# An eight-core transformer kernel: part of the first layer's query layout by DMA, and one operation of the row maxima by a reduction

## The chip, the cores and the metric

The kernel runs on the 8 cores of one Trainium2 chip, each core with its own copy of the program. Cores 0 to 3 are one die, cores 4 to 7 the other. The metric is the time on the device, in microseconds (us), of the slowest core.

Each core has engines that run side by side, each with its own queue of instructions, and wait for one another only by semaphores: TensorE (PE; its weight loads are shown apart as PEld), VectorE (DVE), ScalarE (ACT), GpSimd (POOL) and SyncE (SP), which here only issues DMAs. An engine runs its instructions in the order in which they are written, so an instruction that waits holds everything behind it.

## The reference

A batch of 2 goes through four layers of width 128. The first (L0) is attention with 16 heads of 8, RMS norms and a rotary position, and a gated MLP; the second (L1) causal attention and a GELU MLP; the third (L2) grouped attention with 4 key heads; the fourth (L3) has no attention. What the change touches is in L0:

```
q = rmsnorm(q, q_norm_w)            # over each head's 8 values
k = rmsnorm(k, k_norm_w)
q, k = apply_rope3d(q, k, positions)
attn = softmax(einsum('bnhd,bmhd->bhnm', q, k) * D ** -0.5)
o    = einsum('bhnm,bmhd->bnhd', attn, v)
x    = x + g_msa * (o @ proj_w.T + proj_b)
```

## The kernel before

**Who does what.** Cores 0 to 3 work on the first batch element, cores 4 to 7 on the second. Each computes L0 and L1 for all 512 tokens, four tiles of 128, and the last two layers for its own tile alone.

**Layout of q and k.** A head has only 8 values, but a product of float32 quality is wanted from bf16 operands. So q and k are split into three bf16 parts (high, middle, low: `parts`, made by the stages "split" and "mid"), and each head gets a block of 64 rows in which 6 slots of 8 rows hold one part each (`Q_SLOTS`, `K_SLOTS`), such that one product over 64 rows sums the part products that matter. The 16 heads are 2 halves e of 8 places; half e uses partitions 64e to 64e+63 of `qx` and `kx`, with the slots' rows from `SLOT0[e]` on. The stage "rep" makes this layout: for a unit of four places of one query tile, TensorE multiplies selection matrices `lay_q` with `parts` (12 matmuls of 128x128, line 1268) and ScalarE evicts the bank into `qx` (line 742, 128x512). In L0 q has 8 such units, two for each query tile; k has 8 units of one place (3 matmuls of 128x512, evicted by line 740).

**Attention.** A job is one query tile of one layer (`JOBS`); L0's jobs are 0 to 3. For each of a job's 16 heads TensorE makes the scores with keys along the columns (`smax`, line 1099, 128x512, three banks) and VectorE reduces them to the negated row maximum (`nmax`, line 907). After 8 heads the stage "max_parts" splits the 8 maxima into a bf16 high part (line 918) and a low part (line 919), TensorE transposes them (line 1111), ScalarE copies the result to `max_rows` (line 710) and SP sends it by DMA into four spare rows of `qx` (line 575). There the product for the transposed scores (`st`, line 1128) subtracts the maximum by itself. A tick is one such tile of four heads by 128 keys: `st`, the exponential on ScalarE (`probs`, line 693) and the product with the values (`o_acc`, line 1148). L0 has 16 ticks a job. While TensorE works on the ticks of job j, VectorE is at the maxima of job j+1.

**GpSimd.** Once the first maxima are split (semaphore `nmax_ready`) it scales the output and MLP weights of all four layers by the gates (`gated`, lines 616, 619 and 623) and adds the gated biases to `x` (line 631): 25 TENSOR_TENSOR instructions in a row. It also applies the rotary turn (lines 653 to 659), takes the reciprocal roots of the norms (line 640) and masks L1's diagonal tiles (line 669).

**Order.** Nothing is scheduled at run time. Tables give each stage a point in one common plan (`START_AT`, `REP_START`, `MAX_AT`, `TICK_AT`, `CHAIN_AT`, `REP_AT`), `ORDER` sorts the stages by point, and every engine runs its share of them in that order. `HEAT` adds matmuls without a result behind some stages, from the end of L1 on (line 1188). A chain (`CHAINS`) is a group of tiles taken from the attention of one layer to the q, k and v of the next.

## Time and profile before

| | us |
|---|---|
| median of 3 runs | 243.09 (242.7 to 243.26) |
| the profiled execution's own time | 242.99 |
| span of its slowest core (7), first to last instruction | 241.2 |
| spans of its eight cores | 238.9 to 241.2 |
| busy on core 7: TensorE / VectorE / ScalarE / GpSimd | 201.1 / 153.0 / 140.4 / 45.9 |
| VectorE, row maxima, line 907 | 77.9 in 144 instructions |
| TensorE, `lay_q` matmuls, line 1268, all layers | 14.9 in 192 |
| VectorE, high part of the maxima, line 918 | 18 instructions: 156 / 167 / 7005 ns shortest, median, longest |
| VectorE, low part of the maxima, line 919 | 18 instructions: 166 / 166 / 552 ns |
| TensorE from 176 to 212 us | busy 30.5, granted clock 1.00 throughout |

So 1.8 us of the time lie outside the span. All rows are of core 7 where no other is named. A group of instructions is given with its line, engine and operation, output and inputs; "idle before" names what released the engine. Busy times of TensorE overlap, as one matmul starts before the one ahead has ended. PEclk is the clock that TensorE was granted: 1.00 is 2.4 GHz, 0.50 is 1.2 GHz, and the mean over a stretch lies between.

### The profile page before, as it was taken

The page shows a single profiled execution, that of the slowest core. Times are in us where ns is not written, and L with a number is a line of the kernel's source. Part 1 is how long each engine was busy: PE and PEld are TensorE (multiplying, and loading weights), DVE is VectorE, ACT ScalarE, POOL GpSimd, SP SyncE. Part 2 cuts the span into 40 slices and gives each one's busy share as a digit, 9 for nine tenths or more (in the row PEclk, how much of TensorE's full clock was granted, in tenths as well). Part 3 has the DMA queues.
Part 4 walks back from the last instruction along what each step waited for, and adds up shares of the span by engine and source line. Part 5 has one row for each costly group of instructions (what it writes and reads, how often), then busy time and mean ns, then how long its engine had stood idle before and what let it go on. Part 6 is the DMA issues. An engine that isn't in the chain of part 4 may idle for free.

```text
span 241.2 us, 6280 instructions; the slowest of 8 cores (238.9 to 241.2 us)
## 1 busy us (share of the span) xinstructions
PE 201.1 (83%) x2467; PEld 137.3 (57%) x2467; DVE 153.0 (63%) x392; ACT 140.4 (58%) x292; POOL 45.9 (19%) x96
## 2 busy tenths in 40 slices
PE   0769999189999899799699879999987879997764
PEld 0569545056675566477477657666646755443642
DVE  4787679988978878444757796686334548800231
ACT  5583756147878665765235466769866551287231
POOL 3572007900000101100105022141331100000111
PEclk9995799959999999999959999999999999999999
DMA  4999200000000000000000000000000000000000
GB/s 88 113 375 299 69 0 3 3 1 3 3 3 3 0 3 3 3 3 0 3 1 3 1 3 3 3 3 3 3 0 3 0 0 3 1 5 0 0 4 11
DMA packets 6463, 6.21 MB, mean 26 GB/s; under 512 B 1741, under 2 KB 5410, under 8 KB 6434
## 3 DMA queue, kind: packets, MB, share of 16 engines
q1 hardware_dynamic: 6434, 5.81, 9.1%
q8 instruction: 20, 0.33, 0.5%
q14 instruction: 9, 0.07, 0.1%
HBM read 5.67 MB, written 0.07 MB: 24 GB/s over the span
## 4 chain that ended last, share of the span: by engine, by line
PE 60%; DVE 17%; ACT 8%; issue 5%; DMA 4%; POOL 2%; SPq 2%; DVEq 0%; ACTq 0%; POOLq 0%
PE o_acc L1148 11%; PE spare L1268 9%; PE smax L1099 8%; PE st L1128 7%; DVE nmax L907 6%; DMA wada<-in_wada 4%; PE spare L1315 4%; DVE nmax_parts L918 3%; PE spare L1279 3%; PE st L1188 3%; PE spare L1081 2%; PE smax L1166 2%; ACT probs L693 2%; PE spare L1195 2%; PE spare L1215 2%
## 5 line engine op out<-in xcount | busy, mean ns | idle before, releaser
L907 DVE TENSOR_REDUCE nmax<-smax 128x1 f32<-128x512 f32 (+3 forms) x144 | 77.9, 595 | 17.2 <-PE smax L1099 8.7
L693 ACT ACTIVATE probs<-st 128x512 f32<-128x512 f32 x120 | 65.1, 595 | 15.6 <-PE st L1128 10.3
L1099 PE MATMUL smax<-kx,qx 64*128 64x512 bf16 (+3 forms) x144 | 39.7, 363 | 3.9 <-DVE nmax L907 2.3
L1148 PE MATMUL o_acc<-probs,vx 128*9 128x128 f32 x960 | 39.3, 280 | 0.7 <-POOL probs L669 0.5
L1128 PE MATMUL st<-qx,kx 64*128 64x128 bf16 x416 | 32.8, 225 | 0.7 <-ACT probs L693 0.3
L640 POOL TENSOR_TENSOR rstd<-ve,minus_half 128x1 f32<-128x1 f32 (+1 forms) x17 | 10.4, 609 | 119.7 <-DVE ve L875 77.6
L1148 PEld LDWEIGHTS o_acc<-probs,vx 128*9 128x9 f32 x960 | 19.9, 91 | 11.1 <-issue 2.7
L1128 PEld LDWEIGHTS st<-qx,kx 64*128 64x128 bf16 x416 | 21.4, 97 | 5.6 <-ACT probs L693 2.0
L1099 PEld LDWEIGHTS smax<-kx,qx 64*128 64x128 bf16 x144 | 11.7, 94 | 19.6 <-DVE nmax L907 7.5
L1188 PE MATMUL st<-lay_k,ident 128*128 128x256 bf16 x133 | 19.8, 273 | 0.0
L886 DVE TENSOR_TENSOR x<-spare,x 128x128 f32<-128x128 f32 (+1 forms) x16 | 5.2, 324 | 20.6 <-PE spare L1315 14.2
L740 ACT ACTIVATE kx<-spare,edge 128x512 bf16<-128x512 f32 (+1 forms) x19 | 12.5, 666 | 9.7 <-PE spare L1268 9.6
L1268 PE MATMUL spare<-parts,lay_k 128*128 128x128 bf16 (+2 forms) x114 | 16.3, 278 | 1.7 <-DVE parts L1026 0.7
L669 POOL TENSOR_SCALAR_AFFINE_SELECT probs<-probs 128x512 f32<-128x512 f32 x16 | 10.0, 646 | 39.0 <-ACT probs L693 39.0
L1268 PE MATMUL spare<-parts,lay_q 128*128 128x128 bf16 (+1 forms) x192 | 14.9, 226 | 0.5 <-ACT kx L740 0.4
L742 ACT ACTIVATE qx<-spare 128x512 bf16<-128x512 f32 x13 | 7.8, 598 | 12.2 <-PE spare L1268 12.1
L761 ACT ACTIVATE hT<-spare,mod_shift,mod_scale 128x128 f32<-128x128 f32 (+1 forms) x17 | 8.4, 499 | 10.2 <-PE spare L1215 10.1
L1188 PEld LDWEIGHTS st<-lay_k,ident 128*128 128x128 bf16 x133 | 12.5, 99 | 2.6 <-issue 1.6
L1268 PEld LDWEIGHTS spare<-parts,lay_q 128*128 128x128 bf16 x192 | 11.8, 98 | 3.6 <-ACT kx L740 1.7
L1104 PE MATMUL smax<-mask_h,ident_h 64*128 64x128 bf16 x128 | 13.3, 226 | 0.0
L1268 PEld LDWEIGHTS spare<-parts,lay_k 128*128 128x128 bf16 x114 | 8.6, 100 | 7.4 <-issue 2.1
L1111 PE MATMUL spare<-ident,nmax_parts 128*16 128x128 bf16 x18 | 4.1, 227 | 9.7 <-DVE nmax_parts L919 8.4
(138 smaller groups left out, 293.3 us busy)
## 6 DMA issues: line engine op xcount, KB each, us to landing
wada<-in_wada SPq DMA_DIRECT2D x3, 384.0 KB, 10.3
row<-in_row_vecs SPq DMA_DIRECT2D x1, 896.0 KB, 9.8
wqkv<-in_wqkv SPq DMA_DIRECT2D x3, 192.0 KB, 9.5
wup<-in_wup SPq DMA_DIRECT2D x2, 256.0 KB, 6.6
wdown<-in_wdown SPq DMA_DIRECT2D x2, 256.0 KB, 8.4
wup<-in_wup SPq DMA_DIRECT2D x1, 341.0 KB
qx<-max_rows SPq DMA_DIRECT2D x18, 4.0 KB
x<-in_x SPq DMA_DIRECT2D x2, 128.0 KB, 3.1
```

The costliest lines, as they stand in the source:

```text
L640: pool.tensor_tensor(rstd[m % 2][:, 0:n], ve[m % 2][:, 0:n], minus_half[:, 0:n], ALU.pow).then_inc(rstd_ready, 1)
L669: pool.affine_select(out=here, in_=here, compare_op=ALU.is_ge, fill=0.0, base=0, pattern=[[0, R], [1, 128]], channel_multiplier=-1).then_i ...
L693: nc.scalar.activation(probs[:, v % PROB_SLOTS, :], st[v % ST_BANKS][:, :], ACT.Exp, scale=SCALE).then_inc(exp_done, 1)
L740: last = nc.scalar.activation(into, here, ACT.Identity, bias=edge[:, :])
L907: nc.vector.tensor_reduce(nmax[:, n % NMAX_SLOTS, c:c + 1], smax[i % MAX_BANKS][:, 0:max_keys(j)], AX.X, ALU.max, negate=True).then_inc(sm ...
L1099: last = mm(smax[i % MAX_BANKS][:, 0:n], qx[l % 2][rows_, h % PLACES, q_slice(j)], kx[l % 2][rows_, k_place(l, h), 0:n], start=True, stop= ...
L1104: last = mm(smax[i % MAX_BANKS][:, n - 128:n], ident_h[rows_, plane, :], mask_h[rows_, plane, :], start=False, stop=i2 == 1)
L1128: last = mm(st[v % ST_BANKS][:, 128 * r:128 * r + 128], kx[l % 2][rows_, p, 128 * kt:128 * kt + 128], qx[l % 2][rows_, p, q_slice(j)], sta ...
L1148: last = mm(o_acc[VW * r:VW * r + HD + 1, 128 * g:128 * g + 128], vx[l % 2][:, H * kt + R * g + r, :], probs[:, v % PROB_SLOTS, 128 * r:12 ...
L1188: mm(st[v % ST_BANKS][:, 0:256], ident16[:, :], lay["k"][:, 0, 0:2, :].rearrange("k p m -> k (p m)"), start=True, stop=True)
L1268: last = mm(bank(*s)[:, n * a:n * a + n], lay[side][:, part, p if l < 2 or side == "q" else R * p, :], parts[m % 2][:, part, src:src + n], ...
L1315: last = mm(bank(*s)[:, D * t:D * t + D], hidden[m % 2][0:k, i, 128 * t:128 * t + 128], wdown[l][0:k, i, :], start=i == 0, stop=i == HID_T ...
```

## The change

1. Of L0's 8 q units, the 6 for query tiles 1 to 3 are no longer made by "rep". The new stage "lay" copies them from the three bf16 parts to their rows in `qx0` by 12 DMAs on SP's queue, one for each half and slot. They wait for GpSimd's zeroing of that part of `qx0` (`blank`) and for the low part of q. TensorE waits once for all 12 (`laid`), ahead of the first score product of tile 1.
2. For a DMA to be able to read a part this way, the columns of q and k are put in the order (half, dim, place) in L0: the last step of the norm ("qk_unit") writes to `squares` in that order with two instructions a side in place of one in place, and the selection matrices are built for that order.
3. The high part of the maxima is made by tensor_reduce over an axis of one element; the low part stays a tensor_tensor.
4. The tables of the plan are new.

```
+                if s[0] == "lay":
+                    m, l, side, e, k = s[1:]
+                    if s == FIRST_LAY:
+                        sp.wait_ge(blank, 1)
+                        sp.wait_ge(lo_ready, SPLITS[(m, l)] + 1)
+                    for slot in range(3 * k, 3 * k + 3):
+                        r = HD * (SLOT0[e] + slot)
+                        sp.dma_start(qx[0][r:r + HD, :, 128:N],
+                                     parts[1][HALF * e:HALF * e + HALF, Q_SLOTS[slot], 128:N]).then_inc(laid, 16)
...
+            pool.memset(qx[0][:, :, 128:N].bitcast(f32), 0.0).then_inc(blank, 1)
...
-                    link(nc.vector.tensor_tensor(hi, found, found, ALU.max))
+                    alone = nmax[:, n % NMAX_SLOTS, :].rearrange("p (e r a) -> p e r a", e=2, a=1)
+                    link(nc.vector.tensor_reduce(hi, alone, AX.X, ALU.max))
                     nc.vector.tensor_tensor(lo, found, hi, ALU.subtract).then_inc(nmax_ready, 1)
...
-                    heads = rows[i][:, :].rearrange("p (t d h) -> p t d h", d=HD, h=H)
-                    nc.vector.tensor_tensor(heads, heads, rs.to_broadcast([128, TT, HD, H]), ALU.mult).then_inc(qk_ready, 1)
+                    for e in range(2):
+                        last = nc.vector.tensor_tensor(into[:, :, :, e, :], heads[:, :, :, e, :], wide[:, :, :, e, :], ALU.mult)
+                    last.then_inc(qk_ready, 1)
...
+                        if l == 0 and side == "q" and t > 0:
+                            if "laid" not in known:
+                                known.add("laid")
+                                pe.wait_ge(laid, 16 * LAY_DMAS)
+                            continue
...
-    ('hT', 7, 2, 0): 4, ('split', 7, 2): 4, ('v', 7, 2): 4, ('rep', 7, 2, 'k', 0): 6, ('rep', 7, 2, 'q', 0): 4,
+    ('hT', 7, 2, 0): 4, ('split', 7, 2): 4, ('v', 7, 2): 4, ('rep', 7, 2, 'k', 0): 2, ('rep', 7, 2, 'q', 0): 6,
```

Line numbers after the change are some 10 to 35 higher: 1268 becomes 1301, 1099 becomes 1132, 918 and 919 become 941 and 942.

TensorE at the head of attention, from the second gate product on. `parts0` is k, `parts1` is q; each row of `lay_q` is one unit. Before:

```order
L1268 MATMUL spare0<-parts0,lay_k 128x512 x3
L1268 MATMUL spare1<-parts0,lay_k 128x512 x3
L1268 MATMUL spare0<-parts1,lay_q 128x128 x12
L1268 MATMUL spare1<-parts0,lay_k 128x512 x3
L1268 MATMUL spare0<-parts0,lay_k 128x512 x3
L1268 MATMUL spare1<-parts1,lay_q 128x128 x12
L1099 MATMUL smax0<-kx0,qx0 128x512
```

Now:

```order
L1301 MATMUL spare0<-parts0,lay_k 128x512 x3
L1301 MATMUL spare1<-parts0,lay_k 128x512 x3
L1301 MATMUL spare0<-parts0,lay_k 128x512 x3
L1301 MATMUL spare1<-parts1,lay_q 128x128 x12
L1301 MATMUL spare0<-parts0,lay_k 128x512 x3
L1301 MATMUL spare1<-parts1,lay_q 128x128 x12
L1132 MATMUL smax0<-kx0,qx0 128x512
```

The same six units stand ahead of the first score product; the third k unit has changed places with the first q unit.

VectorE, where the maxima of job 0's second eight heads end and those of job 1 begin. Before:

```order
L907 TENSOR_REDUCE nmax<-smax2 128x1
L907 TENSOR_REDUCE nmax<-smax0 128x1
L918 TENSOR_TENSOR nmax_parts<-nmax 128x2x4
L919 TENSOR_TENSOR nmax_parts<-nmax,nmax_parts 128x2x4
L907 TENSOR_REDUCE nmax<-smax1 128x1
```

Now:

```order
L929 TENSOR_REDUCE nmax<-smax2 128x1
L929 TENSOR_REDUCE nmax<-smax0 128x1
L941 TENSOR_REDUCE nmax_parts<-nmax 128x2x4
L942 TENSOR_TENSOR nmax_parts<-nmax,nmax_parts 128x2x4
L929 TENSOR_REDUCE nmax<-smax1 128x1
```

The place is the same; the operation of the high part is another, that of the low part is not.

TensorE in the ticks of job 1, behind the fold of job 0 (`o_sb`). Before:

```order
L1195 MATMUL spare1<-ident,o_sb 128x128 x4
L1099 MATMUL smax2<-kx0,qx0 128x512
L1128 MATMUL st0<-qx0,kx0 128x128 x4
L1099 MATMUL smax0<-kx0,qx0 128x512
L1128 MATMUL st1<-qx0,kx0 128x128 x4
L1148 MATMUL o_acc<-probs,vx0 9x128 x8
L1111 MATMUL spare0<-ident16,nmax_parts 16x128
L1268 MATMUL spare1<-parts1,lay_q 128x128 x12
L1099 MATMUL smax1<-kx0,qx0 128x512
L1128 MATMUL st0<-qx0,kx0 128x128 x4
```

Now:

```order
L1132 MATMUL smax0<-kx0,qx0 128x512
L1161 MATMUL st1<-qx0,kx0 128x128 x4
L1181 MATMUL o_acc<-probs,vx0 9x128 x8
L1144 MATMUL spare0<-ident16,nmax_parts 16x128
L1228 MATMUL spare1<-ident,o_sb 128x128 x4
L1132 MATMUL smax1<-kx0,qx0 128x512
L1161 MATMUL st0<-qx0,kx0 128x128 x4
```

The fold has moved behind the transpose of the maxima, and the q unit is gone. The other q units of tiles 1 to 3 are gone in the same way: one among the maxima of job 0, one ahead of tick 2, one ahead of tick 10, two together ahead of tick 22. On GpSimd the same 25 instructions stand in a row, with the first addition to `x` behind L0's weights in place of behind L1's. On SP the 12 new DMAs stand behind all weight loads and ahead of the first `max_rows`. From the attention of L1 on, units and stages change places by one or two rows, and the matmuls without a result go from 133 to 126.

## Rows read from the trace of the kernel before

**Rows 1.** Timeline, 36 to 52 us: start, length, engine, line, operation, count, idle before.
```profile
37.92 0.45 POOL L616 TENSOR_TENSOR wout<-wout,gates 128x128 f32<-128x128 f32 x1 [18.12 <-DVE nmax_parts L919]
37.92 3.87 DVE L907 TENSOR_REDUCE nmax<-smax 128x1 f32<-128x512 f32 x6
...
38.46 11.86 SPq L575 DMA_DIRECT2D qx<-max_rows  x2
...
40.32 0.24 PEld L1128 LDWEIGHTS st<-qx,kx 64*128 64x128 bf16 x7 [0.16 <-DMA qx<-max_rows]
...
41.64 0.39 PE L1099 MATMUL smax<-kx,qx 64*128 64x512 bf16 x1
...
41.82 7.00 DVE L918 TENSOR_TENSOR nmax_parts<-nmax 128x8 bf16<-128x8 f32 x1
...
47.94 0.87 POOL L623 TENSOR_TENSOR bias_g<-row,gates 128x128 f32<-128x128 f32 x2
...
49.08 0.27 PE L1111 MATMUL spare<-ident,nmax_parts 128*16 128x128 bf16 x1 [6.24 <-DVE nmax_parts L919]
```

**Rows 2.** Busy time by stretch: length, then PE, PEld, DVE, ACT, POOL, granted clock, DMA.
```profile
49.00:55.00 6.00, 5.92 (x82) 3.76 (x83) 4.90 (x9) 3.53 (x7) 0.00 (x0) 0.53 0.00 1
55.00:60.00 5.00, 4.92 (x104) 3.42 (x105) 4.12 (x9) 3.87 (x8) 0.00 (x0) 1.00 0.02 4
60.00:73.00 13.00, 12.83 (x250) 9.12 (x242) 10.78 (x22) 10.68 (x22) 0.00 (x0) 1.00 0.01 3
...
120.00:124.00 4.00, 4.00 (x24) 2.75 (x23) 2.56 (x9) 1.00 (x3) 0.20 (x1) 0.50 0.00 0
```

**Rows 3.** Timeline, 115.3 to 116.4 us.
```profile
115.68 0.45 POOL L631 TENSOR_TENSOR x<-x,bias_g 128x128 f32<-128x128 f32 x1 [4.71 <-DVE xn L964]
115.84 0.32 DVE L919 TENSOR_TENSOR nmax_parts<-nmax,nmax_parts 128x8 bf16<-128x8 f32 x1
```

**Rows 4.** Timeline, 141.5 to 143.8 us.
```profile
141.96 1.37 POOL L669 TENSOR_SCALAR_AFFINE_SELECT probs<-probs 128x512 f32<-128x512 f32 x2 [9.25 <-ACT probs L693]
142.17 0.59 DVE L918 TENSOR_TENSOR nmax_parts<-nmax 128x8 bf16<-128x8 f32 x1
142.80 0.55 DVE L919 TENSOR_TENSOR nmax_parts<-nmax,nmax_parts 128x8 bf16<-128x8 f32 x1
```

**Rows 5.** Timeline, the rotary turn of q.
```profile
16.98 0.51 POOL L654 TENSOR_TENSOR turned<-rows,sines 128x192 f32<-128x192 f32 x1
...
17.14 0.50 DVE L1006 TENSOR_TENSOR newton<-qk_rs 128x128 f32<-128x128 f32 x1
17.45 0.56 POOL L655 TENSOR_TENSOR turned<-rows,sines 128x192 f32<-128x192 f32 x1
```

**Rows 6.** The chain that ended last, in order of time, its `lay_q` pieces after 50 us.
```profile
56.06 0.78 PE spare L1268 x12
...
62.97 0.78 PE spare L1268 x12
...
67.67 1.45 PE spare L1268 x24
```

**Rows 7.** Who waited for whom, VectorE, 55 to 73 us: total, times, longest.
```profile
DVE nmax L907 <- PE smax L1099: 2.5, 3, 1.1
```

**Rows 8.** Timeline, three places in the first 37 us.
```profile
1.56 0.74 POOL L590 MEMSET lay_k<- 128x768 f32 x1
...
4.46 0.71 POOL L640 TENSOR_TENSOR rstd<-ve,minus_half 128x2 f32<-128x2 f32 x1 [2.16 <-DVE ve L872]
...
25.28 1.48 DVE L1026 TENSOR_TENSOR parts<-rest,parts 128x512 bf16<-128x512 f32 x2
```

**Rows 9.** Instructions of tile `max_rows`, its DMAs: shortest, median and longest issue, ns.
```profile
L575 SPq DMA_DIRECT2D qx<-max_rows x18: 625/626/757, 38.5 to 212.4; - x18
```

**Rows 10.** Spans and mean granted clock of the cores, two of one die.
```profile
core 4: 239.2 us, clock 0.979
core 5: 241.1 us, clock 0.950
```

More of the change, by code:

```diff
@@ L236, in make_plan @@
         put(at + 2 * n + 2 + FOLD_LAG[j], "fold", j)
+    for m, at in LAY_AT.items():
+        units = [("q", e, k) for e in range(2) for k in range(2)]
+        for at_unit, unit in zip(at, units, strict=True):
+            put(at_unit, "lay", m, NEXT[m], *unit)
     for m, at in CHAIN_AT.items():
@@ L283 @@
 LAST_REP = {s[1]: s for s in ORDER if s[0] == "rep"}
+FIRST_LAY = next(s for s in ORDER if s[0] == "lay")
 def order(name):
@@ L1244, in stage @@
                         for t in range(TT):
-                            last = nc.tensor.transpose(bank(*s)[:, 128 * t:128 * t + 128], rows[m][:, 128 * t:128 * t + 128],
+                            last = nc.tensor.transpose(bank(*s)[:, 128 * t:128 * t + 128], squares[m][:, 128 * t:128 * t + 128],
                                                        ident[:, :])
@@ L1328 @@
     f = np.ascontiguousarray
-    turned = np.arange(D).reshape(H, HD).T.reshape(D)
+    by_dim = np.arange(D).reshape(H, HD).T.reshape(D)
+    turned = np.arange(D).reshape(2, PLACES, HD).transpose(0, 2, 1).reshape(D)
     shared = np.repeat(np.arange(D // R).reshape(GROUPS, 1, HD), R, axis=1).reshape(D)
```

52 lines of the change are left out of this document (30 added, 22 removed), and 40 rows, old and new, of tables (CHAIN_AT, HEAT, MAX_AT).

## The prediction

> **What bounds the kernel now.** I read the chain that ended last first, then the busy time by stretch, then the timeline where something odd stood. The chain is mostly TensorE, with one foreign piece: at 41.82 us VectorE's L918, the high part of the maxima, takes 7.00 us for 8 numbers a partition [rows 1]. The same timeline shows why. GpSimd has run its 25 scaling and bias instructions without a gap since 37.92, the last two (0.87 us together, from 47.94) end at 48.81, and L918 ends at 48.82. So VectorE is kept out until GpSimd's run is over. TensorE stands for 6.24 us behind the transpose of these maxima (L1111) [rows 1], and its clock shows it: between 49 and 55 us it is busy for 5.92 of 6.00 us at a mean clock of 0.53, near the 1.2 GHz level [rows 2]. From 55 to 73 us TensorE is the bound (17.75 of 18.00 us busy, clock 1.00), VectorE close behind it (14.90 us) [rows 2]. The change works at these two places: the `lay_q` units in TensorE's stream, and L918.
>
> **The q units.** Six units leave, each 12 matmuls on TensorE and one eviction. The first two stand where they cost nothing: from 31 to 41.8 us VectorE goes from maximum to maximum (six in 3.87 us behind 37.92 [rows 1]), and the second of them runs just ahead of the 7 us stall. The other four lie on the chain: 0.78 + 0.78 + 1.45 = 3.01 us [rows 6]. Next late behind them is VectorE, which in 55 to 73 us waits 2.5 us in all for score products [rows 7]; what it does not wait it cannot give back, so 2.5 us would be gained if all these waits went, 3.0 if TensorE's time were all that counts. But both engines would then be busy for nearly the same time: 17.75 - 3.01 = 14.74 us on TensorE and 14.90 on VectorE, of about 15.3, and two engines that feed each other through three banks do not run without any wait. I take 2.3 us, ends 1.5 and 3.0.
>
> **The twelve DMAs.** They wait for the low part of q, ready at 25.28 + 1.48 = 26.76 us [rows 8], and for GpSimd's zeros; the weight loads ahead of them on SP are issued by then. The trace has no such copy. The nearest row is the `max_rows` DMA, also from partition to partition: 0.63 us an issue [rows 9], and from issue (38.46) to the release of TensorE (40.32) 1.86 us [rows 1]. Twelve issues are 7.5 us, so the last one starts near 33.7 and lands near 35.6; TensorE needs them at 41.64, at job 1's first score product [rows 1]. Six us of slack, and if the stall stays, far more, because TensorE then stands until 49 us anyway. The copies are 48 KB where `max_rows` is 4 KB, so the upper bound is higher: at twice the issue time and 3 us of landing it is 26.76 + 15.0 + 3.0 = 44.8, 3.1 us late at the score product and with `max_rows` of job 0 queued behind them (issued at 41.8 instead of 38.46). With the stall in place even that is covered. Lower bound: nothing. I take nothing.
>
> **The zeros.** GpSimd gets a memset of 1536 words a partition at 2.3 us. The one ahead of it, of 768, takes 0.74 us, so this one 1.5 us; GpSimd then stands idle for 2.16 us until 4.46 [rows 8]. Cover 2.16 against 1.5: nothing, and at most 0.1 us if it takes half as long again.
>
> **The norm's last step** becomes four VectorE instructions of 256 elements in place of two of 512. Same elements, two more starts: about 0.15 us later for q, and half that for k, whose high part is what the first unit waits for. That is on the path to the first score product: +0.1 us (0 to 0.3). The six units ahead of that product are the same in number; the order k k k q k q lets ScalarE and TensorE alternate as before, 0 +- 0.3.
>
> **The high part by tensor_reduce.** This is the step that decides. L918 has two inputs in SBUF; as a reduction it has one. All the reductions of L907 during GpSimd's run keep their length (six in 3.87 us [rows 1]), so a VectorE instruction without a second SBUF input is not held (their source is PSUM, which is a reservation). I take it that L941 runs in its usual 0.16 us. But the next instruction on the same queue, L942, still subtracts two SBUF operands, and its result is what TensorE's transpose waits for. Is the low part held as well? Beside an addition of GpSimd from 115.68 to 116.13 it takes 0.32 us, in place of the usual 0.17 (the table of the time before), and ends at 116.16; beside two maskings it takes 0.55 and ends at 143.35, just behind the second of them [rows 3, 4]. So L919 is kept out just as L918 is. In the trace it comes out short at 48.86 only because L918 has sat the run out. With L918 gone it starts at about 42.0, with 6.8 us of GpSimd's run ahead of it, and the plan's new points for `gated` don't shorten this run: GpSimd starts when the first maxima are split and has the same 25 instructions. The stall goes from one line to the next: gain 0.
>
> Is it sure that one waits for the whole run? Not quite. During the rotary turn VectorE's L1006 got in between two back-to-back GpSimd instructions (it started at 17.14, the one in its way ended at 17.49, it was done at 17.64) [rows 5], and L918 got in between the two maskings [rows 4]. Only in the run of weight scalings did it not get in between any. The instructions around it are what differs, and L942 meets the same ones.
>
> The Trainium skill, "SBUF — State Buffer", section "Who interferes with whom", states that a VectorE instruction with two SBUF inputs and a GpSimd instruction that reads SBUF exclude each other, each for one whole instruction, and that tensor_reduce is free of this. By its first half the low part stays exposed, and the trace agrees (0.32 and 0.55 us for 0.17). By its wording on one instruction the wait would be no more than what is left of one, 0.45 us, and the time would be that of the first rival; here the trace differs, with 7.00 of the 10.9 us that the 25 instructions take, so some 16 of them.
>
> **The new plan.** From 97 us on stages change places by a row or two. I see no queue that becomes shorter by itself. What can move is the clock: from 120 to 124 us TensorE is at 0.50 [rows 2], behind a stretch in which it waited for VectorE, and the cores differ just in this: core 4 has a mean clock of 0.979 and 239.2 us, core 5 of 0.950 and 241.1 [rows 10]. So one step more or less of such slow clock is worth about 1.9 us. I take 0, ends -1.9 and +1.9.
>
> **Sum.** 242.99 - 2.3 + 0.1 = 240.8 us for the profiled execution. It is within 0.1 us of the median of the runs (243.09), so I forecast **240.8 us**, its own range 238.0 to 242.5.
>
> **Rivals.**
>
> *The stall vanishes.* L942 slips in at the first change of GpSimd instructions, as L1006 did, or the mixed types of its operands spare it. Then L1111 comes at about 42.5 in place of 49.08: 6.6 us. TensorE keeps its clock: its 5.92 us between 49 and 55 at 0.53 are some 3.1 us of work at 1.00, but VectorE is busy for 4.90 of these 6.00 us and lets no more than 1.1 through [rows 2]. 240.8 - 6.6 - 1.1 = 233.1, range 230.5 to 235. For it: rows 4 and 5. Against it: rows 1, and that L919 is held in rows 3 and 4.
>
> *The new order gives the gain back.* The 2.2 us are there at 73 us, but the stages of the chains then meet VectorE's maxima in L1, where TensorE already waits, and one step of slow clock (1.9 us) is added: 242.7, within 0.2% of before.
>
> *The clock falls twice (slower).* The tail of L1 and the head of L2 lose filling matmuls (133 to 126; the k unit of the last chain has 2 in place of 6). If TensorE waits there long enough for its clock to fall as it did behind the waits at 42 and at 116 us, work between 185 and 212 us runs at 1.2 GHz. One such step beside one near 120 us costs 2 x 1.9 = 3.8: 244.6. It decides from a loss of 2.8 us on, since that eats 2.2 and passes 0.2% (0.5 us). Against it: from 176 to 212 us TensorE is at clock 1.00 now, although it is busy for only 30.5 of these 36 us (the same table).
>
> *Late copies (does not do what it says).* If an issue takes over 1.2 us, the DMAs take the place of the first wait. Behind the stall this is covered up to some 6 us; without the stall it takes 1 to 3 us of the first rival's gain, which its range holds. It has no chance of its own.
>
> **Chances.** Stall handed on, 240.8: 0.63. Stall gone, 233.1: 0.21. Gain given back, 242.7: 0.08. Slower, 244.6: 0.08. About 0.2% (0.5 us) is what a measurement of this kernel can tell from no change. Of the first case I count 0.03 as no change, so faster 0.81, same 0.11, slower 0.08. The range has to reach into the second case, since leaving it out would leave out more than 2 in 10: 231.5 to 242.6.
>
> **What would show it.** The trace after should have no `lay_q` of L0 beyond two units; L941 at 0.16 us everywhere; L942 with one instance of about 6.8 us that ends with GpSimd's run near 48.9 us; the transpose L1144 behind it at about 49; a clock near 0.5 until 55 us; and job 1's end (ScalarE's copy of `o_acc`, 73.8 us before) some 2.2 us sooner. The prediction is wrong if L942's longest is under 1 us, if TensorE waits for the copies, or if VectorE's waits in 55 to 73 us do not shrink.

## The result and the profile after

The changed kernel takes **232.33 us** (median of 4 runs, 231.9 to 233.7) where the kernel before takes 243.18 us in the same set (242.7 to 243.8): ratio 0.9552, 95% interval 0.9520 to 0.9584, so 10.9 us less. The forecast was 240.8 us, 2.2 us less than before, with a range down to 231.5. One execution of e2 below (244.03 us) had all its cores at a granted clock of 0.83 to 0.86, and its numbers are given without it.

The slowest core is 4, with a span of 230.5 us. The first view is its timeline from 37 to 50 us, in the columns of [rows 1].

```profile
38.09 0.46 POOL L637 TENSOR_TENSOR wout<-wout,gates 128x128 f32<-128x128 f32 x1 [18.11 <-DVE nmax_parts L942]
...
38.51 1.28 POOL L640 TENSOR_TENSOR wdown<-wdown,gates 128x128 f32<-128x128 f32 x3
...
39.75 0.45 POOL L644 TENSOR_TENSOR bias_g<-row,gates 128x128 f32<-128x128 f32 x1
...
40.27 0.73 POOL L652 TENSOR_TENSOR x<-x,bias_g 128x256 f32<-128x256 f32 x1
...
41.38 1.70 POOL L640 TENSOR_TENSOR wdown<-wdown,gates 128x128 f32<-128x128 f32 x4
41.92 0.16 DVE L941 TENSOR_REDUCE nmax_parts<-nmax 128x8 bf16<-128x8 f32 x1
42.12 0.17 DVE L942 TENSOR_TENSOR nmax_parts<-nmax,nmax_parts 128x8 bf16<-128x8 f32 x1
42.20 5.05 DVE L929 TENSOR_REDUCE nmax<-smax 128x1 f32<-128x512 f32 x8
...
47.29 0.16 DVE L941 TENSOR_REDUCE nmax_parts<-nmax 128x8 bf16<-128x8 f32 x1
...
47.48 1.68 DVE L942 TENSOR_TENSOR nmax_parts<-nmax,nmax_parts 128x8 bf16<-128x8 f32 x1
48.28 0.86 POOL L644 TENSOR_TENSOR bias_g<-row,gates 128x128 f32<-128x128 f32 x2
...
49.22 0.22 PE L1144 MATMUL spare<-ident,nmax_parts 128*16 128x128 bf16 x1 [1.11 <-DVE nmax_parts L942]
```

Three readings. The 7.00 us of [rows 1] are gone: both parts of the maxima take 0.16 and 0.17 us in the middle of GpSimd's run (0.2 to 0.5 us for the low part in the other cores). That run still has its 25 instructions, but there is a break in it: the one at 39.75 ends at 40.20, the next, the first addition to `x`, starts at 40.27, since it waits for the completion of the one ahead of it (`pool.wait_ge(gated_ready, l + 1)`, a semaphore that the instruction at 39.75 raises). In the kernel before the same instruction is followed without a gap (GpSimd's rows alone):

```profile
38.33 1.27 POOL L619 TENSOR_TENSOR wdown<-wdown,gates 128x128 f32<-128x128 f32 x3
39.56 0.45 POOL L623 TENSOR_TENSOR bias_g<-row,gates 128x128 f32<-128x128 f32 x1
39.98 0.45 POOL L616 TENSOR_TENSOR wout<-wout,gates 128x128 f32<-128x128 f32 x1
```

And a smaller wait is new: at 47.48 the low part takes 1.68 us and ends with the run, at 49.14 to 49.16.

Busy time by stretch, in the columns of [rows 2].

```profile
50.00:55.00 5.00, 4.94 (x69) 2.45 (x61) 3.66 (x7) 3.20 (x7) 0.00 (x0) 0.66 0.02 4
...
112.00:116.00 4.00, 3.86 (x25) 2.78 (x26) 2.84 (x11) 1.00 (x3) 0.51 (x1) 0.61 0.00 1
116.00:120.00 4.00, 4.00 (x31) 3.35 (x31) 2.13 (x7) 2.03 (x5) 1.22 (x2) 0.54 0.00 0
```

TensorE is still slow behind the wait at 47 to 49 us (0.66). The slow stretch of the kernel before at 120 us (0.50 in [rows 2]) is still there as well: it has come some 8 us sooner with the rest of L1 (0.61 and 0.54 from 112 to 120 us). From 55 to 73 us the two kernels are at different work, since the new one ends job 1 some 8 us sooner, so these stretches are not compared.

Instructions of the copies and of the units by their source line or tile, durations in ns, then first and last start in us:

```profile
L589 SPq DMA_DIRECT2D qx<-parts x12: 613/614/1752, 27.1 to 35.6; - x12
...
L1301 PE MATMUL spare<-parts,lay_q x120: 219/219/283, 28.9 to 191.0; 128*128 128x128 bf16 x96, 128*128 128x256 bf16 x24
```

So 72 of the 192 `lay_q` matmuls have left, six units of 12.

To see where time goes I use the ends of the jobs (ScalarE's copy of `o_acc`), each the median of the eight cores of the profiled execution, in us. The first maximum moves from one execution to the next of the same kernel, by 0.6 us between the changed kernel and e15 and by 1.8 us between e5 (32.6) and e16, so each row is read against its own first column, and half a microsecond means nothing.

| kernel | first maximum | job 0 | job 1 | job 3 | job 5 | job 7 | last job | end |
|---|---|---|---|---|---|---|---|---|
| before | 31.0 | 60.3 | 73.7 | 114.5 | 149.7 | 180.1 | 220.0 | 240.4 |
| after | 31.4 | 53.2 | 65.4 | 106.4 | 140.1 | 170.5 | 208.9 | 229.2 |
| e1, reduction alone | 31.5 | 60.7 | 74.1 | 114.9 | 148.6 | 178.9 | 218.9 | 239.7 |
| e4, new GpSimd order alone | 31.1 | 53.6 | 67.0 | 107.7 | 143.0 | 173.4 | 213.3 | 233.7 |
| e11, layout with the old plan | 31.6 | 60.3 | 72.0 | 112.8 | 146.6 | 176.9 | 217.0 | 237.3 |
| e3, layout, new plan, old GpSimd order | 31.2 | 59.8 | 71.9 | 112.9 | 147.2 | 177.6 | 216.1 | 236.4 |
| e15, the changed kernel again | 30.8 | 52.6 | 64.7 | 105.7 | 139.5 | 169.9 | 208.3 | 228.7 |
| e16, after with a second break | 30.8 | 51.3 | 63.5 | 104.5 | 138.5 | 168.8 | 207.3 | 227.6 |

### The profile page after: what moved, and what is told of

Its sections match the earlier page's. It is cut to its first block, busy times and chain, and to the rows that moved or that the text cites. A ratio compares the mean times of both kernels' runs of the same rounds, so it can differ in the third digit from the quotient of the medians.

```text
span 230.5 us, 6118 instructions; the slowest of 8 cores (228.3 to 230.5 us)
## 1 busy us (share of the span) xinstructions
PE 195.1 (85%) x2386; PEld 132.0 (57%) x2388; DVE 148.3 (64%) x394; ACT 137.7 (60%) x286; POOL 47.3 (21%) x97
## 4 chain that ended last, share of the span: by engine, by line
PE 58%; DVE 22%; ACT 8%; issue 5%; DMA 3%; POOL 1%; SPq 1%; DVEq 0%; ACTq 0%
PE o_acc L1181 11%; DVE nmax L929 10%; PE st L1161 7%; PE spare L1301 7%; PE smax L1132 7%; PE spare L1348 4%; PE st L1221 3%; PE spare L1312 3%; PE spare L1114 2%; PE spare L1228 2%; ACT probs L714 2%; PE spare L1248 2%; DMA qx<-max_rows 2%; DMA wada<-in_wada 2%; PE spare L1263 2%
## 5 line engine op out<-in xcount | busy, mean ns | idle before, releaser
L1181 PE MATMUL o_acc<-probs,vx 128*9 128x128 f32 x960 | 38.6, 278 | 0.4 <-POOL probs L690 0.4
L1161 PE MATMUL st<-qx,kx 64*128 64x128 bf16 x416 | 32.0, 221 | 1.1 <-ACT probs L714 0.7
L1161 PEld LDWEIGHTS st<-qx,kx 64*128 64x128 bf16 x416 | 20.7, 95 | 7.8 <-ACT probs L714 4.4
L1132 PEld LDWEIGHTS smax<-kx,qx 64*128 64x128 bf16 x144 | 11.9, 94 | 20.8 <-DVE nmax L929 10.3
L1221 PE MATMUL st<-lay_k,ident 128*128 128x256 bf16 x126 | 19.2, 273 | 0.5 <-ACT probs L714 0.5
L781 ACT ACTIVATE hT<-spare,mod_shift,mod_scale 128x128 f32<-128x128 f32 (+1 forms) x17 | 8.4, 496 | 11.9 <-PE spare L1248 10.3
L1137 PE MATMUL smax<-mask_h,ident_h 64*128 64x128 bf16 x128 | 14.3, 225 | 0.0
L1221 PEld LDWEIGHTS st<-lay_k,ident 128*128 128x128 bf16 x126 | 11.8, 99 | 3.4 <-issue 1.4
L1248 PE MATMUL spare<-ident,xn 128*128 128x128 f32 x23 | 6.5, 329 | 5.6 <-DVE xn L987 5.1
L1137 PEld LDWEIGHTS smax<-mask_h,ident_h 64*128 64x128 bf16 x128 | 9.9, 98 | 1.9
L1348 PE MATMUL spare<-wdown,hidden 128*128 128x128 f32 (+1 forms) x68 | 9.9, 288 | 1.1 <-ACT hidden L830 0.8
L1063 DVE RECIPROCAL rden<-spare 128x16 f32<-128x16 f32 x9 | 2.3, 252 | 12.9 <-PE spare L1228 12.9
## 6 DMA issues: line engine op xcount, KB each, us to landing
wada<-in_wada SPq DMA_DIRECT2D x3, 384.0 KB, 10.9
```

The source lines that it names most:

```text
L1132: last = mm(smax[i % MAX_BANKS][:, 0:n], qx[l % 2][rows_, h % PLACES, q_slice(j)], kx[l % 2][rows_, k_place(l, h), 0:n], start=True, stop= ...
L1137: last = mm(smax[i % MAX_BANKS][:, n - 128:n], ident_h[rows_, plane, :], mask_h[rows_, plane, :], start=False, stop=i2 == 1)
L1161: last = mm(st[v % ST_BANKS][:, 128 * r:128 * r + 128], kx[l % 2][rows_, p, 128 * kt:128 * kt + 128], qx[l % 2][rows_, p, q_slice(j)], sta ...
L1181: last = mm(o_acc[VW * r:VW * r + HD + 1, 128 * g:128 * g + 128], vx[l % 2][:, H * kt + R * g + r, :], probs[:, v % PROB_SLOTS, 128 * r:12 ...
L1221: mm(st[v % ST_BANKS][:, 0:256], ident16[:, :], lay["k"][:, 0, 0:2, :].rearrange("k p m -> k (p m)"), start=True, stop=True)
L1248: last = nc.tensor.transpose(bank(*s)[:, 128 * t:128 * t + 128], xn[m % 2][:, t, :], ident[:, :])
```

## The experiments

GpSimd's 25 instructions are numbered by their place in the run; "VectorE arrives in instruction 10" means that its operation on the maxima starts while instruction 10 runs. A break is a wait of GpSimd for its own last instruction, 0.08 us in each case. Ratios are to the kernel before, measured in the same set.

### Which part of the change removes the stall?

Theory "place": how GpSimd's run stands when VectorE arrives decides. Theory "operands": the form of the high part decides.

**e1**: the kernel before with the reduction alone.

```
-                    link(nc.vector.tensor_tensor(hi, found, found, ALU.max))
+                    link(nc.vector.tensor_reduce(hi, alone, AX.X, ALU.max))
```

> The kernel before with one edit: the high part of the maxima is made by tensor_reduce. Theory T1 (place in GpSimd's run: what keeps a VectorE instruction with two SBUF inputs out is how far GpSimd's run of weight scalings has come without a wait of its own; the operands do not matter): the run is as before, so the low part, now first to ask for the port at about 42.0 us, is kept out for some 6.8 us; time 243 us, ratio 1.00. Theory T2 (operands: it is the form of the high part, twice the same float32 tensor, that is kept out for the whole run, the low part waits for one GpSimd instruction at most): the low part takes under 0.5 us; about 6.6 us for the stall and 1.1 us for the clock are gained, 235.5 us, ratio 0.968.

244.41 us, ratio 1.0024 (1.0001 to 1.0046). The timeline:

```profile
43.25 0.16 DVE L919 TENSOR_REDUCE nmax_parts<-nmax 128x8 bf16<-128x8 f32 x1
43.44 6.82 DVE L920 TENSOR_TENSOR nmax_parts<-nmax,nmax_parts 128x8 bf16<-128x8 f32 x1
```

The reduction is not held and the subtraction behind it takes the stall over, 6.8 us in all eight cores. This is what the prediction said of L941 and L942, here in the kernel before.

**e2**: the changed kernel with the high part by tensor_tensor again.

```
-                    link(nc.vector.tensor_reduce(hi, alone, AX.X, ALU.max))
+                    link(nc.vector.tensor_tensor(hi, found, found, ALU.max))
```

> The changed kernel with the high part of the maxima made by tensor_tensor again; layout by DMA and plan stay. T1 (place in the run): GpSimd's first addition to x stands right behind L0's weights and waits for them, so its run is broken at 40.3 us; the high part gets in at about 42 us behind one instruction, and only the later maxima at 47.3 us wait for the run's end (1.7 us); time 232 to 233 us. T2 (operands): the high part is kept out from 42 us to the end of the run near 49 us, 6.8 us, and the clock falls; 240 us, ratio 0.987.

232.76 us (median of three executions, 231.6 to 234.0), ratio 0.9563 (0.9510 to 0.9616), against 0.9552 with the reduction. The two operations take 0.2 to 0.4 us each at 42 us. The operand form is worth nothing that can be measured.

**e3**: the changed kernel with the first addition to `x` behind L1's weights, as before.

```
-    ... (('gated', 0), 62), (('bias', 0, 0, 0), 62), (('bias', 1, 0, 0), 80), (('gated', 1), 62),
+    ... (('gated', 0), 62), (('gated', 1), 62), (('bias', 0, 0, 0), 62), (('bias', 1, 0, 0), 80),
```

> The changed kernel with GpSimd's order of before: its first addition to x stands behind L1's weights again, nothing else moves. T1 (place in the run): no wait breaks the run, so the low part is kept out from 42.0 us to the run's end at about 48.9, 6.8 us; time 240 us, ratio 0.987. T2 (operands): nothing changes, the low part waits for one instruction at most at 42 us; 232.3 us, ratio 0.955.

239.05 us, ratio 0.9831 (0.9795 to 0.9867); L942 takes 6.6 to 6.9 us. This one move within GpSimd's queue is worth 6.3 us against e2 in the same set, and 6.8 us by the ratios of e3 and the changed kernel, of 10.9 in all.

**e4**: the reverse, the kernel before with only that addition moved ahead.

```
-    ... (('gated', 0), 54), (('bias', 0, 0, 0), 61), ...
+    ... (('gated', 0), 54), (('bias', 0, 0, 0), 55), ...
```

> The kernel before with one edit: GpSimd's first addition to x stands right behind L0's weights, as in the changed kernel. T1 (place in the run): the high part (tensor_tensor) gets in at about 42 us; 235.5 us, ratio 0.968. T2 (operands): the high part is kept out for 7 us as before; 243 us, ratio 1.00.

236.98 us, ratio 0.9735 (0.9701 to 0.9768), 6.4 us less than before. In the table (6.7 us there) they are complete at the end of job 0 and stay as they are to the end. "Place" holds in all four runs.

### Is it the break, and where must it stand?

**e5**: the changed kernel with a second break, ahead of instruction 20.

```
-                pool.wait_ge(gated_ready, l + 1)
+                pool.wait_ge(gated_ready, 3 if (m, l, w) == (1, 0, 0) else l + 1)
```

> The changed kernel, with one edit: the second addition to x (GpSimd's instruction 20 of the 25) waits for the completion of the instruction ahead of it, so that GpSimd's run has a second break of about 0.08 us there. In the changed kernel the only break is ahead of instruction 6; the first pair of the second maxima split (arrival in instruction 9, the fourth since the break) waited 0.4 us at most, the one at 47.4 us (arrival in instruction 22, the 17th since the break) took 1.68 us, to the run's end. Theory 1 (the number of GpSimd instructions since its last real wait decides whether VectorE is let in): the pair at 47.4 us, now in the third instruction since a break, ends within 0.5 us, the low part takes under 0.6 us, TensorE's wait for it (1.11 us) is gone, and the kernel gains up to 1.1 us: ratio to the kernel before about 0.951 where the changed kernel had 0.9552. Theory 2 (VectorE got in at 42 us because of something else than the break, such as which weights GpSimd reads then): the low part takes 1.6 us as before, the ratio stays at 0.955.

231.5 us, ratio 0.9471 (0.9447 to 0.9494). The low part at 47 us takes 0.17 to 0.35 us in all cores, so the second break lets the second pair in too. The time is lower than the 0.951 expected; e15 and e16 below measure both kernels in one set.

**e6**: the kernel before with a break ahead of instruction 3.

```
+                    if (l, i) == (0, 0):
+                        last.then_inc(scaled, 1)
+                        pool.wait_ge(scaled, 1)
```

> The kernel before, with one break in GpSimd's run of 25, ahead of instruction 3. VectorE's high part arrives in instruction 10, the eighth since this break, where it arrived fourth in the new order (let in) and tenth in the old one (kept out for 7.0 us). Theory 1 with a limit of 5 to 7 instructions: the stall stays, 6.8 us, time 243.3. Theory 1 with a limit of 8 or more: the stall goes, the high part takes 0.3 to 0.4 us, time about 237. Either way it narrows the limit. Theory 2 (the break as such is not the cause, but the addition to x standing early): the stall stays. An alternative of theory 1 by time since the break (3.0 us here, 1.7 us in the new order) is not told apart by this run.

244.41 us, ratio 0.9989 (0.9973 to 1.0004). Seven cores are kept out for 7.1 us; in core 5 the high part took 0.45 us. A break alone is not enough, and this place is on the edge.

**e7**: the kernel before with a break ahead of instruction 13, behind VectorE's arrival.

```
-                pool.wait_ge(gated_ready, l + 1)
+                pool.wait_ge(gated_ready, 2 if (m, l, w) == (0, 0, 0) else l + 1)
```

> The kernel before, with one break in GpSimd's run ahead of instruction 13, behind the place where VectorE arrives (instruction 10). Theory 1a (a break lets in whoever already waits): the high part, which took 7.0 us, ends at the break, at about 43.3 us after 1.4 us; TensorE's stall shrinks by 5.6 us and the time is about 237.5. Theory 1b (the state is settled when VectorE arrives, a break behind it does nothing): 7.0 us and 243.3. By both the break itself costs no more than 0.1 us.

237.47 us, ratio 0.9714 (0.9676 to 0.9752). From its timeline:

```profile
43.04 1.13 DVE L918 TENSOR_TENSOR nmax_parts<-nmax 128x8 bf16<-128x8 f32 x1
43.27 0.88 POOL L623 TENSOR_TENSOR bias_g<-row,gates 128x128 f32<-128x128 f32 x2
44.20 0.17 DVE L919 TENSOR_TENSOR nmax_parts<-nmax,nmax_parts 128x8 bf16<-128x8 f32 x1
44.22 0.74 POOL L631 TENSOR_TENSOR x<-x,bias_g 128x256 f32<-128x256 f32 x1
```

The high part ends at 44.17, as GpSimd stands between 44.15 and 44.22. A break also frees a VectorE that already waits. But the next pair, arriving in instruction 23, the 11th since the break, came in as well (0.2 and 0.38 us in all cores), where the tenth of an unbroken run is kept out in the kernel before. So the count alone does not explain it.

**e8**: the kernel before with its down weights of L0 and L1 scaled by two large instructions in place of six: 21 instructions in 10.3 us.

```
+                n = 2 if l == 0 else HID_TILES[l] if l == 1 else 0
+                if n:
+                    last = pool.tensor_tensor(wdown[l][:, 0:n, :], wdown[l][:, 0:n, :],
+                                              gates[:, l, 1:2, :].to_broadcast([128, n, D]), ALU.mult)
```

> The kernel before, with the same work in fewer GpSimd instructions: the scalings of the MLP's down weights of L0 (two of its three tiles) and of L1 (all four tiles) are one instruction each, so that the run has 21 instructions in about the same 10.9 us, without a break. VectorE arrives 3.9 us behind the start as before, but in the sixth instruction instead of the tenth. If the number of instructions decides: the high part waits only for the rest of the one that runs (1.75 us long, so up to 1 us) and the time falls to about 237.5. If the time since the break decides (let in after 1.7 us, kept out after 3.9 us): kept out to the end of the run, some 6.8 us, time 243.3.

242.97 us (median of six executions, 0.993 of the kernel before); the stated ratio, 0.9918 (0.9873 to 0.9963), is of two of them. The time says little here, since the slowest core counts. In four cores the high part takes 6.4 us, in four 0.19, at the same 3.90 us behind the start in all of them. Neither prediction was met; the arrival was in instruction 7, not 6.

### What the break repairs

The one thing in the run that is not uniform is instruction 4 (3 in e8): the third tile of L0's down weights has 85 rows, so it works on 85 partitions and all others on 128. Theory A: behind it GpSimd's partitions are out of step, and no moment comes at which all of them are between two instructions, until a break lines them up. Theory B: the number of instructions alone. The cuts of e9, e10 and e14 leave out that TensorE's wait for L0's down weights moves with the scaling, that of e13 a small DMA that fills the added rows ahead of the run.

**e9**: the kernel before with the narrow instruction moved from place 4 to place 24. No break.

```
-                for i in range(HID_TILES[l]):
+                tiles = [(l, i) for i in range(HID_TILES[l]) if (l, i) != (0, 2)] + [(0, 2)] * (l == 3)
+                for j, i in tiles:
```

> The kernel before, with one instruction moved within GpSimd's run: the scaling of the third tile of L0's down weights, the only one of the 25 that works on fewer than 128 partitions (85), goes from place 4 to place 24. No break is added. Theory A (GpSimd's parts fall out of step behind an instruction that leaves some partitions out, and then never leave the memory together until a break lines them up again): with the odd one behind it, VectorE, which arrives in instruction 10, is let in at the next change: high part 0.3 to 0.4 us, low part under 0.6 us, time about 237. Theory B (the number of instructions since the last break alone decides; let in as the fourth and fifth, on the edge at seven and eight, kept out as the tenth): kept out as before for 6.8 us, time 243.3. Since one pair came in as the 11th since a break in the run with the break ahead of instruction 13, with no odd instruction between, I hold A for the likelier.

237.61 us, ratio 0.9746 (0.9708 to 0.9784), 0.28 to 0.30 and 0.38 us in all eight cores. Theory A.

**e10**: the changed kernel with the narrow instruction moved from place 4, ahead of the break, to place 8, behind it.

```
+                tiles = [(l, i) for i in range(HID_TILES[l]) if (l, i) != (0, 2)]
+                if l == 1:
+                    tiles.insert(1, (0, 2))
```

> The changed kernel, with the same 85-partition scaling moved from place 4 of GpSimd's run, ahead of its break, to place 8, between the break and the place where VectorE arrives (instruction 9). Everything else is as it was. Theory A (the instruction with fewer partitions is what puts GpSimd out of step): the low part at 42 us, which took 0.17 to 0.20 us, is now kept out in most or all cores until the run ends, 6 to 7 us, and the time is about 239. Theory B (only the number of instructions since the break): no change at 42 us, low part under 0.4 us, time as the changed kernel's (ratio 0.955).

Four executions: 239.06, 239.03, 233.37, 233.34 us. In the profiled one (239.06) core 3 alone has the stall, and alone is long (237.3 us, the others 228.6 to 230.4):

```profile
41.99 0.16 DVE L944 TENSOR_REDUCE nmax_parts<-nmax 128x8 bf16<-128x8 f32 x1
42.19 6.82 DVE L945 TENSOR_TENSOR nmax_parts<-nmax,nmax_parts 128x8 bf16<-128x8 f32 x1
```

Less than I expected ("most or all cores"): one or two instructions behind the narrow one, one core in eight is kept out here. By the spans of all four executions it is 2 of 32 cores (one of 237.3 us in each long execution). The stated ratio, 0.9556, rests on the two short executions; half of the executions lose 5.7 us.

**e13**: the kernel before with instruction 4 widened to 128 partitions in its place.

```
-                    k = hid_rows(l, i)
+                    k = 128
```

> The kernel before, with GpSimd's instruction 4 (third tile of L0's down weights) widened from 85 partitions to all 128; it stands where it stood, and the run has no break. One small DMA fills the 43 added partitions with numbers that nobody uses. If the narrow instruction is what keeps VectorE out (theory A): high part at 41.9 us 0.3 us, low part 0.4 us, time about 237.5 (ratio 0.973), as where it was moved behind. If the moving did it (another order of weights, the number of instructions between the bias rows and the rest): kept out 7.0 us, 243.3.

236.94 us, ratio 0.9720 (0.9680 to 0.9761), and in all eight cores:

```profile
42.22 0.30 DVE L922 TENSOR_TENSOR nmax_parts<-nmax 128x8 bf16<-128x8 f32 x1
42.45 0.87 POOL L627 TENSOR_TENSOR bias_g<-row,gates 128x128 f32<-128x128 f32 x2
42.55 0.38 DVE L923 TENSOR_TENSOR nmax_parts<-nmax,nmax_parts 128x8 bf16<-128x8 f32 x1
```

**e14**: e9 with another instruction, 3, narrowed instead.

```
-                    k = hid_rows(j, i)
+                    k = 85 if (j, i) == (0, 1) else hid_rows(j, i)
```

> The run in which the 85-partition scaling stands last (237.6 us, VectorE let in at 42 us in all cores), with another instruction made narrow in its place: the scaling of the second tile of L0's down weights (instruction 3) works on partitions 0 to 84 only, so 43 rows of that weight stay unscaled. Theory A (width decides, whichever instruction it is): VectorE, arriving seven instructions behind it without a break between, is kept out to the run's end in most or all cores, 6.8 to 7.0 us, time 243 to 244. If it is not the width: let in as before, 237.6.

243.58 us, ratio 1.0004 (0.9984 to 1.0024), in all eight cores as here:

```profile
41.64 7.00 DVE L919 TENSOR_TENSOR nmax_parts<-nmax 128x8 bf16<-128x8 f32 x1
...
48.90 0.27 PE L1112 MATMUL spare<-ident,nmax_parts 128*16 128x128 bf16 x1 [6.23 <-DVE nmax_parts L920]
```

Widening one instruction removes the stall, narrowing another brings it back to 7.00 us. The width is the cause of the stall in this run. The first arrivals together (without e7, let in at its break, and e12, where none falls into the run), with the share of the cores in which VectorE was let in ahead of the run's end:

| run | VectorE arrives in | break ahead of | narrow one | cores let in |
|---|---|---|---|---|
| before, e1, e3, e11 | 10 or 11 | none | 4 | 0 of 32 |
| e14 | 10 | none | 3 | 0 of 8 |
| e6 | 10 | 3 | 4 | 1 of 8 |
| e8 | 7 | none | 3 | 4 of 8 |
| e10 | 9 or 10 | 5 | 8 | 7 of 8 |
| after, e2, e4, e5, e15, e16 | 9 to 11 | 6 | 4 (before the break) | 48 of 48 |
| e9, e13 | 10 | none | 24, none | 16 of 16 |

The further the narrow one lies back in the same stretch (1 or 2, 4, 6, 7), the fewer come in (7, 4, 1, 0 of 8). At a distance of six the stretch counts too: 1 of 8 with the break of e6, none in the kernel before, which has no break. Without a narrow one there is a slower drift: a second arrival in instruction 21 or 22 is kept out to the run's end in 31 of 32 cores with the break ahead of 6 (after, e2, e4, e15) and in 16 of 16 without one (e9, e13), while the 11th since a break came in in 8 of 8 (e7).

### What the layout and the copies are worth

**e11**: the layout by DMA, the norm and the reduction, with the old tables, out of which only the six units are taken.

```
-    ('k', 6): 48, ('k', 7): 47, ('q', 2): 43, ('q', 3): 57, ('q', 4): 74, ('q', 5): 95, ('q', 6): 108, ('q', 7): 107,
+    ('k', 6): 48, ('k', 7): 47,
```

> The layout by twelve DMAs, the two-step norm and the reduction, all with the tables of the plan of before (only the six q units are taken out of them), so that GpSimd's order is the old one too. Compared with the kernel before it gives the worth of the layout alone; compared with the run that has the new plan but GpSimd's old order (239.05 us against 243.34, 4.3 us less) it gives the worth of the rest of the new plan. My prediction's sum: the units that leave are worth 2.3 us (1.5 to 3.0) and the norm costs 0.1, the stall stays (low part 6.8 us), so a ratio of 0.991 (0.988 to 0.994), and the remaining 2.1 us come from the new plan. Rival: the layout is worth all 4.3 us, since TensorE's clock in L0 and the maxima behind it gain too (ratio 0.982), and the other tables do nothing.

241.64 us, ratio 0.9889 (0.9864 to 0.9914): 2.7 us. The forecast of this part, 2.2 us after the norm's 0.1, lies within that interval. VectorE's waits for score products from 55 to 72 us, in every core as here on core 7:

```profile
DVE nmax L929 <- PE smax L1132: 1.5, 2, 0.8
```

The kernel before has 2.5 us in [rows 7] (2.4 to 3.1 over its cores). Of e11's gain the table shows 1.7 us at the end of job 1 and another 1.4 between the ends of jobs 3 and 5. The second piece is not shown to be the layout's: e1, which has the reduction and no new layout, has it as well (33.7 us between these two ends, e11 33.8, before 35.2), and its cause was not looked for. e3 (0.9831) adds the rest of the new plan: 1.4 us, which by the intervals of the two ratios can be 0.3 to 2.5. In the table e3 is 1.6 us shorter than e11 from job 7 to the last job (38.5 us for 40.1), and loses 0.7 ahead of it.

**e12**: the changed kernel with each copy issued twice.

```
+                        sp.dma_start(twin[r:r + HD, :, :], parts[1][HALF * e:HALF * e + HALF, Q_SLOTS[slot], 128:N]).then_inc(twinned, 16)
                         sp.dma_start(qx[0][r:r + HD, :, 128:N],
```

> The changed kernel, with each of the twelve layout DMAs issued twice (the first of each pair into a spare tile that nobody reads): 24 issues of 0.61 us, 7.3 us more on SP's queue ahead of the first maxima rows. In the changed kernel the last issue stands at 35.6 us and TensorE needs the copies at its first score product of job 1, near 41 us. If the twelve are hidden with a slack of 4 to 5 us: the last issue moves to about 43 us, TensorE then waits some 3 to 4 us for the maxima rows (issued behind them) and for the copies, and the time grows by 3 to 4 us (ratio about 0.970); the twelve themselves then cost nothing. If instead the copies already bind in the changed kernel, the full 7.3 us are added (ratio 0.985). If SP's issue is much faster for these than its rows show, nothing changes.

242.55 us, ratio 0.9930 (0.9909 to 0.9950): 9.2 us worse than the changed kernel, where I expected 3 to 4. The chain that ended last, first of the changed kernel, then of this one:

```profile
38.56 1.94 DMA qx<-max_rows
```

```profile
43.65 0.81 SPq L591
...
44.50 6.32 DMA qx<-max_rows
```

The issues moved as expected (the last one from 35.6 to 43.7 us). What I had not counted is that the 4 KB of `max_rows` land 6.32 us after their issue behind 24 copies, and 1.94 us behind twelve. The traffic of the 24 outlasts their issues: the DMA engines' share is 0.59 from 44 to 48 us, 0.53 from 48.5 to 49 and 0.02 from 49.5 on. In the changed kernel the copies' traffic has ended before `max_rows` is issued (length and columns as above, last two numbers DMA share and GB/s):

```profile
37.00:37.50 0.50, 0.50 (x3) 0.18 (x2) 0.50 (x2) 0.36 (x1) 0.00 (x0) 1.00 0.25 71
37.50:38.00 0.50, 0.04 (x1) 0.00 (x0) 0.47 (x4) 0.32 (x1) 0.00 (x0) 1.00 0.00 0
```

The twelve are hidden, with some 1 us ahead of `max_rows` and about 3 us ahead of job 1's first score product, near 41 us.

### A version that beats both

**e15**: the changed kernel once more, and **e16**: e5 once more, in one set.

> The changed kernel itself, in one set with the two-break version below. Both theories: ratio 0.955 (0.952 to 0.958), low part at 42 us 0.17 to 0.4 us, at 47 us 1.6 to 1.7 us.

> The changed kernel with the second addition to x waiting for the completion of the instruction ahead of it (a second break in GpSimd's run, ahead of instruction 20). If its first measurement holds (ratio 0.9471 against 0.9552 of the changed kernel, in different sets): 0.947, below the changed kernel's interval in the same set. If that was the sets' difference: 0.951 to 0.953, of which 1.1 us at most (0.0045) comes from TensorE's wait at 47 us.

e15: 231.99 us (231.87 to 232.13), ratio 0.9522 (0.9501 to 0.9543). e16: 231.09 us (230.50 to 231.45), ratio 0.9485 (0.9463 to 0.9507). The times do not overlap; the difference is 0.9 us, close to the 1.1 us of TensorE's wait at 47 us, and the table has it already at the end of job 0 (1.3 us). The larger one between e5 and the first measurement of the changed kernel (0.9471 for 0.9552) did not come again in one set. Busy time from 50 to 55 us, of e15 and of e16:

```profile
50.00:55.00 5.00, 4.84 (x62) 2.60 (x59) 3.54 (x7) 3.08 (x7) 0.00 (x0) 0.66 0.02 4
```

```profile
50.00:55.00 5.00, 4.88 (x85) 2.92 (x77) 4.87 (x12) 3.72 (x9) 0.00 (x0) 1.00 0.01 3
```

With the wait gone TensorE also keeps its clock (1.00 for 0.66).

## Why the prediction was wrong

**The failed step** is in "The high part by tensor_reduce": "the plan's new points for `gated` don't shorten this run: GpSimd starts when the first maxima are split and has the same 25 instructions. The stall goes from one line to the next: gain 0." The run is not shorter indeed (10.9 us before, 11.05 after), but the stall does not hang on its length. I read the order for the number of instructions and not for waits between them: the first addition, moved right behind the instruction that makes its bias, has to wait for it. That break lies behind the narrow instruction and ahead of VectorE's arrival, which is just where it works. So L942 took 0.17 us where this step has 6.8, and that is 6.3 to 6.8 us of the time (e3). I saw in [rows 5] and [rows 4] that VectorE gets in between two GpSimd instructions, and put it to "the instructions around it" in this run without asking which; it was the one on 85 partitions, which the code shows (the third tile has 85 rows) and the timeline row at 38.33 us above hides, as it is counted among "x3" of 128x128.

**The other steps.**

- *The reduction is not held, the subtraction is*: right (e1, 0.16 and 6.8 us), and so the reduction gains nothing (e2). With the old GpSimd order the forecast case came about: e3, 239.05 us for 240.8, the difference being the new plan's 1.4 us and 0.5 of the layout.
- *The q units*, 2.3 us less the norm's 0.1: measured 2.7 us (e11), but only 1.7 of them by job 1's end, where the text had expected 2.2. VectorE's waits fell from 2.5 to 1.5 us, as it said they must, though not by as much. That the total comes out close is in part luck, since the rest arises between jobs 3 and 5, where the prediction had put nothing.
- *The twelve copies at nothing*: right, but the slack was thinner than worked out. The last issue came at 35.6 us, not 33.7 (one issue took 1.75 us), and the traffic lasted to 37.5, not 35.6. The upper bound (3.1 us late at twice the issue time) was too kind: it took `max_rows` for late only by its place in the queue, and e12 shows that its landing stretches as well.
- *The zeros* took 1.38 us for 1.5, all of it in GpSimd's idle time; *the norm's last step* takes 1.43 us in four instructions for 1.29 in two: 0.14 for 0.15.
- *The new plan*, 0 within 1.9: 1.4 us gained in its other tables (e3 against e11). The second clock step of the slower rival did not come: from 164 to 220 us the granted clock is 1.00 in every core of the changed kernel.
- *The rival that the stall vanishes* gave 233.1 us, and 232.33 were measured. It was near by luck in part: it counted 6.6 us for the stall and 1.1 for the clock, 7.7 together, where e4 and e3 show 6.3 to 6.8 for both, and it had nothing for the new plan's 1.4. VectorE does get in at the next change of instructions, as this rival says, but because of the break behind the narrow instruction; its operands are not the reason (e2).

The sum by measured terms: 6.8 us (e3 against the changed kernel, 0.9831 to 0.9552), 1.4 and 2.7 make 10.9. It has to come out, as each term is the difference between two neighbours in a series from the kernel before over e11 and e3 to the changed kernel; e4, which measures the first term from the other side (6.4 us), is the independent support.

The rule of the Trainium skill that the prediction weighed ("SBUF — State Buffer", "Who interferes with whom": each holds the shared ports for one whole instruction) agrees with e13, e9 and the changed kernel, where VectorE's operation takes 0.5 us at most at 42 us. It does not agree with the kernel before, where VectorE waits through some 16 instructions, nor with the changed kernel at 47 us, where it waits for 1.7 us to the run's end.

## What to carry to other kernels

Where a profile shows VectorE held far longer than one GpSimd instruction, look for a GpSimd instruction on fewer partitions ahead of it in the same unbroken run: widen it, move it behind, or let GpSimd wait once for its own last result between it and VectorE's arrival (0.08 us against 7). In a moved table entry, read not only which instructions stand in a row but which of them now waits for its neighbour. And a small DMA that is needed at once should not be queued behind bulk copies, even if its issue is on time.

## What the runs showed of the hardware

- A two-operand VectorE instruction was let in between two back-to-back GpSimd instructions within 0.2 to 0.5 us in all cores if all of GpSimd's instructions since its last wait, up to 11 here, spanned the same partitions. If one of them spanned 85 of 128, it was kept out to the run's end, 7.0 us here, the more often the further that one lay back: in 1 core of 8 at a distance of one or two (e10), in 4 of 8 at four (e8), in all at seven (e14). That the cause is the width was shown both ways (e13, e14), with no other width than 85 tried; that partitions out of step are what it does is my reading, which no trace here shows directly.
- The Trainium skill, "Perfetto Trace Analysis", section "GPSIMD Engine Instruction", states that the engine is eight processors of 16 partitions each with an execution queue of its own, and that nothing synchronizes them apart from what instructions do themselves. By these figures an instruction on 85 partitions gives two of the eight nothing to do, and they could run ahead; this is my estimate, and no trace here shows the eight apart. The seven rows of the table above fit it. The same section says that the separate queues usually don't matter; if they are the cause, they mattered by 7 us here.
- The drift without a narrow instruction (in as the 11th since a break, out as the 16th or 17th in 31 of 32 cores, and as the 22nd of an unbroken run in 16 of 16) was only observed. Where its limit lies, and whether it goes by time or by count, stays open.
- A 4 KB DMA took 1.94 us to land where little else was under way, and 6.32 us behind 24 copies of 48 KB each (e12).
